# Cross-attention over projected values in 32x64 tiles, in a six-layer decoder on one core

## The chip, the cores and the metric

One Trainium2 chip, one of its cores. The metric is the device time of the whole kernel in microseconds, the median of the runs. All data is fp32.

## The reference

Three short cross-attention blocks come first (L0, L1, L2) and are not touched here. Then come six decoder layers over x (8 batches x 112 tokens x 256) with a context of 8 x 375 x 128, 16 heads of 64 columns:

```python
H, D = 16, 64
def _mha(s, t, kv_w, q_w, o_w, o_b, mask):
    k, v = jnp.split(s @ kv_w, 2, axis=-1)
    q = t @ q_w
    k, v, q = (_heads(k), _heads(v), _heads(q))
    scores = jnp.einsum('bhqd,bhkd->bhqk', q, k) * D ** (-0.5)
    scores = jnp.where(mask[:, None] == 0, jnp.float32(-1000000000.0), scores)
    attn = jax.nn.softmax(scores, axis=-1)
    o = jnp.einsum('bhqk,bhkd->bhqd', attn, v)
    return o.transpose(0, 2, 1, 3).reshape(...) @ o_w + o_b
def step(t, p):
    tn = _ln(t, norm_g, norm_b)
    t = _mha(tn, tn, skv, sq, sow, sob, tgt_mask) + t      # self-attention
    tn = _ln(t, norm_g, norm_b)
    t = _mha(src, tn, ckv, cq, cow, cob, src_mask) + t     # cross-attention; src is the context
    tn = _ln(t, pg, pb)
    return t + (jax.nn.relu(tn @ w1 + b1) @ w2 + b2)
```

## The kernel before

The decoder works on pairs of batches: 6 layers x 4 pairs = 24 iterations (`it`), each with 2 x 112 = 224 tokens (T2). Every engine has its own program; semaphores join them. TensorE's order is written out by hand: an iteration holds this pair's cross-attention and feed-forward, and the next pair's self-attention, woven in. PSUM has eight banks of 512 columns, each with one name: proj0, proj1, score0, score1, tr0, tr1, sum0, sum1. `fill` waits until a bank is evicted, `done` says that it is full. ScalarE takes proj0, tr0 and sum0; VectorE takes proj1, tr1 and sum1.

One iteration on TensorE. (1) The next tokens' self-attention values in four parts (`values`, 6 matmuls of 512 columns each): part 0, then the self-attention's output rows of this pair (`out_rows`), parts 1 and 2 as cover for the residual and the layer norm, then the transposed normed tokens (`normed`), part 3. (2) Cross-attention folds keys into queries: `c_q` gives queries, `c_kT` (L1052) turns each head's query into 128 context columns, and ScalarE and VectorE split it into a high and a low part (`qc_high`, `qc_low`, 128 x 2 batches x 1792 rows; a row is a head and a token). (3) The loop over t: 28 tiles of 128 rows (NT; 14 for each batch). Each has three matmuls `score` against the context's parts; VectorE takes the maximum (L1758), ScalarE the exponential (L1182), VectorE the reciprocal (L1767), Pool the product (L677), and VectorE transposes 32x32 blocks (L1776) three tiles later, into `pT`. Keys and queries of the next self-attention stand at steps KEY_STEPS and QUERY_STEPS.

(4) The sums (L1094). After each seven tiles (a half, m = 0 to 3) the transposed probabilities multiply the raw context `ctx4`. A 32x32 transposition leaves key k of block j in partition 32g + k for the rows of quarter g of each tile, so the four quarters g are four row strips of 32, each with its own bank: 12 blocks j x 4 quarters, each 32 rows x 128 columns of weights by 224 moving columns. They come in three pieces in the t loop, and for the last half in one block behind it.

(5) The summed contexts, evicted into `cT`, go through `c_v` head by head (L1115: 16 matmuls, 64 output partitions each, 224 columns), are evicted to `oT`, and go to the output rows with `c_o`. (6) The feed-forward and the rest of the next self-attention.

At its start an iteration loads `ctx4` for the next pair in 12 transfers behind the cross-attention's output rows; the context transposed, `ctxT`, stays in SBUF for all pairs, masked once in front of the decoder. `w_vq_parts` holds first the value weights of the self-attention, then the query weights: Pool starts the second load when the four value parts are done.

Of the kernel before, what the change touches and what calls it, by code (L numbers as in the profile page):

```python
# [38 lines left out]
def attention_layers(nc, x, ctx_nat, ctx_tr, self_mask, ctx_mask, front, dec, out):  # L39
# [45 lines left out]
    QC = {"proj0": V2, "proj1": 1 + V2, "tr0": 0, "tr1": 0}  # L85
    QC_LAST = {"proj0": 0, "proj1": 1, "tr0": 0, "tr1": 0}
# [4 lines left out]
    CV_FILLS = HALF // 2  # L91
    CA_OUT = Q_END + CV_FILLS
# [15 lines left out]
    PIECES = 3  # L108
    assert ROWS % P == 0 and TB % (HALVES // NB) == 0 and KB % PIECES == 0 and HT * P == ROWS // 2


    DUOS = SG // 2
    KEY_STEPS = {t: c for c, t in enumerate((1, 2, 3, 4, 6, 7, 9, 10))}
    QUERY_STEPS = {t: c for c, t in enumerate((14, 16, 17, 19, 21, 23, NT, NT + 2))}
    SUM_STEPS = {HT * m + t: (m, i) for m in range(HALVES - 1) for i, t in enumerate((11, 13, 15))}
    SUM_STEPS.update({NT + 4 + i: (HALVES - 1, i) for i in range(PIECES)})
    TAKE_STEPS = {HT * m + 16: m for m in range(HALVES - 2)}
    SCORE_0 = NT + 1
    END = NT + 4 + PIECES
    SUM_Q = 2  # L120
    SUM_BANKS = ("sum0", "sum1", "tr0", "tr1")
    BEFORE_SUMS = {"sum0": 1 + HALF, "sum1": 1 + HALF, "tr0": QC_FILLS, "tr1": QC_FILLS}
    MAIN = {"proj0": V2 + QC_FILLS + HC + CV_FILLS + 1 + FC // 2 + 1, "proj1": FF_OUT + 1, "score0": (SG + NT) // 2,
            "score1": (SG + NT) // 2, "tr0": QC_FILLS + HALVES + SG // 2, "tr1": QC_FILLS + HALVES + SG // 2,
# [9 lines left out]
    class Place:  # L134


        def __init__(self, part, it=0):
            self.part, self.it, self.n = part, it, {}
            self.self_0 = NT if part == 2 else 0
            self.tr_0 = QC_FILLS + HALVES if part == 2 else 0  # L140
# [39 lines left out]
    with scope:  # L180
# [9 lines left out]
        def sem(name):  # L190
# [7 lines left out]
        ctxT = sb("ctxT", [P, B * S2])  # L198
        ctx4 = sb("ctx4", [P, NB, KB, C])
# [36 lines left out]
        cT = qcT  # L236
# [4 lines left out]
        pT = sb("pT", [P, 2, HT, S2B])  # L241
        probT = pT[0:KR, 0, :, :].rearrange("p t k -> p (t k)")[:, 0:2 * KJ * G * S]\
            .rearrange("p (n j s) -> p n j s", n=2, j=KJ)
        tnT_next_full = pT[:, 1, HT - 2:HT, :].rearrange("p t k -> p (t k)")[:, 0:EK * T2].rearrange("p (k t) -> p k t", k=EK)
# [4 lines left out]
        rtotal = sb("rtotal", [P, G * SG + NT])  # L249
# [5 lines left out]
        def heads(a, first):  # L255

            return a.rearrange("p b (h s) -> p h b s", h=H)[:, first:first + G - 1:2]

        def context_rows(m, g):

            b, first = m // (HALVES // NB), m % (HALVES // NB) * HT * P
            return cT[:, b, first:first + HT * P].rearrange("p (t q) -> p t q", q=P)[:, :, g * R:(g + 1) * R]
# [11 lines left out]
        pT_rest = pT[:, 1, :, :].rearrange("p t k -> p (t k)")  # L274
# [6 lines left out]
        def by_batch(a):  # L281
# [13 lines left out]
        fctxN = [ctx4[0:KR, :, :, :].rearrange("p b j c -> p (b j c)")[:, u * NB * KJ * C:(u + 1) * NB * KJ * C]  # L295
                 .rearrange("p (b j c) -> p b j c", b=NB, j=KJ) for u in range(NU)]
        fcmask = [a[:, u % 2 * NB * S2:(u % 2 + 1) * NB * S2].bitcast(i32).rearrange("p (b s) -> p b s", b=NB)
                  for u, a in enumerate((co_flat, co_flat, pT_rest, pT_rest))]
# [23 lines left out]
        fmask_loaded = sem("fmask_loaded")  # L322
# [36 lines left out]
        CTX_DMAS = GROUPS * (NB + 1)  # L359
# [6 lines left out]
        def _(sp):  # L366
# [3 lines left out]
            def load_pair_fmask(u):  # L370
                sp.dma_start(fcmask[u], ctx_mask[ds(u * NB, NB)].partition_broadcast(P)).then_inc(fmask_loaded, 16)

            def load_pair_ctx4(p):
                whole = KB - 1
                for g in range(GROUPS):
                    for b in range(NB):
                        sp.dma_start(ctx4[g * R:(g + 1) * R, b, 0:whole, :],
                                     ctx_nat[ds(p * NB + b, 1), 0:whole * R].rearrange("o (j k) c -> k (o j) c", k=R))\
                            .then_inc(ctx_loaded, 16)
                    sp.dma_start(ctx4[g * R:g * R + KEYS[whole], :, whole, :],  # L380
                                 ctx_nat[ds(p * NB, NB), whole * R:S2].rearrange("b k c -> k b c")).then_inc(ctx_loaded, 16)
# [43 lines left out]
            def load_c_q_o(l):  # L425
                sp.dma_start(c_q[:, :, :], chunks(dec["ca_q"], l)).then_inc(loaded["c_q"], 16)
                sp.dma_start(c_o[:, :, :], chunks(dec["ca_ow"], l)).then_inc(loaded["c_o"], 16)
# [46 lines left out]
            for u in range(NU):  # L474
                load_pair_fmask(u)
# [19 lines left out]
            load_pair_ctx4(0)  # L495
# [3 lines left out]
            for it in range(L * PAIRS):  # L499
# [32 lines left out]
                sp.wait_ge(ready["proj1"], at.at("proj1", CA_OUT + 1))  # L532
                load_pair_cmask(next_p)
                load_pair_ctx4(next_p)
# [15 lines left out]
        def _(pool):  # L550
# [92 lines left out]
            for l in range(L):  # L643
                for p in range(PAIRS):
# [9 lines left out]
                    pool.wait_ge(ctx_masked, PAIRS)  # L654
                    whole = ctxT[:, ds(p * (NB * S2), NB * S2)].rearrange("p (b s) -> p b s", b=NB)
# [13 lines left out]
                    if it < LAST:  # L669
                        pool.wait_ge(ready["proj1"], at.at("proj1", SA_OUT + 1 + V2))  # L670
                        load_parts(it + 1, "sa_q", "w_q")
# [1219 lines left out]
```

## Time and profile before

| | |
|---|---|
| Median of 3 runs | 2777.88 us (2776.84 to 2779.40) |
| Span of the profiled execution | 2771.0 us |
| TensorE busy, matmuls | 2720.3 us (98%), 24290 records |
| TensorE busy, weight loads | 2285.8 us (82%) |
| VectorE / ScalarE / GpSimd busy | 1695.6 / 1272.8 / 1171.6 us |
| The sums, L1094 | 500.4 us busy, 9216 records |

The profile is of one execution. A matmul in fp32 stands in it as two records (two passes), each with a weight load. Matmuls overlap in the array and their ends are modelled, so the distance from start to start says more than a duration.

### The profile page before, as it was taken

The page shows a single profiled execution, that of the slowest core. Times are in us where ns is not written, and L with a number is a line of the kernel's source. Part 1 is how long each engine was busy: PE and PEld are TensorE (multiplying, and loading weights), DVE is VectorE, ACT ScalarE, POOL GpSimd, SP SyncE. Part 2 cuts the span into 40 slices and gives each one's busy share as a digit, 9 for nine tenths or more (in the row PEclk, how much of TensorE's full clock was granted, in tenths as well). Part 3 has the DMA queues.
Part 4 walks back from the last instruction along what each step waited for, and adds up shares of the span by engine and source line. Part 5 has one row for each costly group of instructions (what it writes and reads, how often), then busy time and mean ns, then how long its engine had stood idle before and what let it go on. Part 6 is the DMA issues. An engine that isn't in the chain of part 4 may idle for free.

```text
span 2771.0 us, 64393 instructions
## 1 busy us (share of the span) xinstructions
PE 2720.3 (98%) x24290; PEld 2285.8 (82%) x24290; DVE 1695.6 (61%) x6361; ACT 1272.8 (46%) x4171; POOL 1171.6 (42%) x1452
## 2 busy tenths in 40 slices
PE   8889999999999999999999999999999999999998
PEld 7768888888888888888888888888888888888876
DVE  3547656656566566576565665665765665656655
ACT  3335445444454454454454444544544544445443
POOL 2434544444445245444344354443454443334423
PEclk9999999999999999999999999999999999999999
DMA  6363433444433435435336245336343344333230
GB/s 203 122 200 101 148 109 121 140 115 158 140 92 138 140 90 187 125 110 161 91 111 196 79 140 164 91 111 190 103 149 107 114 140 113 114 97 90 97 93 5
DMA packets 178841, 346.00 MB, mean 125 GB/s; under 512 B 18333, under 2 KB 142822, under 8 KB 169446
## 3 DMA queue, kind: packets, MB, share of 16 engines
q1 hardware_dynamic: 168454, 195.08, 24.4%
q0 software_dynamic: 10080, 146.81, 14.5%
q8 instruction: 195, 3.19, 0.5%
q14 instruction: 112, 0.92, 0.1%
HBM read 303.18 MB, written 38.67 MB: 123 GB/s over the span
## 4 chain that ended last, share of the span: by engine, by line
PE 85%; POOL 7%; DVE 5%; issue 2%; DMA 1%; ACT 1%; DVEq 0%; SPq 0%; POOLq 0%; ACTq 0%
PE proj L727 19%; PE sum L1094 16%; PE score L727 14%; PE proj L747 8%; PE sum L727 6%; PE sum L747 5%; PE score L940 3%; PE proj L1115 3%; PE sum L964 3%; PE tr L951 2%; POOL rstd L624 2%; PE proj L1052 2%; PE tr L1052 1%; POOL stage_parts L590 1%; PE tr L1094 1%
## 5 line engine op out<-in xcount | busy, mean ns | idle before, releaser
L677 POOL TENSOR_TENSOR prob<-prob,rtotal 128x375 f32<-128x375 f32 x672 | 544.7, 813 | 569.4 <-DVE rtotal L1767 567.2
L1182 ACT ACTIVATE prob<-prob,negmax 128x375 f32<-128x375 f32 (+1 forms) x686 | 418.6, 610 | 390.5 <-DVE negmax L1758 370.0
L1094 PE MATMUL sum<-pT,ctx 32*128 32x224 f32 (+1 forms) x4608 | 500.4, 358 | 1.1 <-DVE qcT L1748 1.1
L1094 PE MATMUL tr<-pT,ctx 32*128 32x224 f32 (+1 forms) x4608 | 500.3, 358 | 0.0
L1094 PEld LDWEIGHTS sum<-pT,ctx 32*128 32x128 f32 (+1 forms) x4608 | 417.2, 185 | 53.5 <-issue 46.1
L1758 DVE CUSTOM_DVE_ANT_0 prob<-score,cbias 128x375 f32<-128x375 f32 x672 | 358.1, 533 | 135.3 <-PE score L727 128.9
L1094 PEld LDWEIGHTS tr<-pT,ctx 32*128 32x128 f32 (+1 forms) x4608 | 417.1, 185 | 0.0
L1776 DVE STREAM_TRANSPOSE pT<-prob 128x384 f32<-128x384 f32 x672 | 373.2, 558 | 0.9 <-POOL prob L677 0.6
L727 PE MATMUL score<-ctx_parts,qc_high 128*128 128x376 f32 x1344 | 369.3, 356 | 3.4 <-DVE negmax L1758 3.4
L631 POOL TENSOR_TENSOR prob<-prob,rtotal 112x448 f32<-112x448 f32 x192 | 178.8, 932 | 398.9 <-DVE rtotal L1622 398.9
L1279 ACT ACTIVATE prob<-prob,negmax 112x112 f32<-112x112 f32 x768 | 287.5, 377 | 82.9 <-DVE negmax L1640 80.3
L727 PEld LDWEIGHTS score<-ctx_parts,qc_high 128*128 128x128 f32 x1344 | 209.3, 189 | 69.4 <-issue 47.6
L727 PE MATMUL score<-ctx_parts,qc_low 128*128 128x376 f32 x672 | 224.9, 335 | 0.0
L1286 ACT ACTIVATE v<-proj 112x512 f32<-112x512 f32 x48 | 28.7, 597 | 342.4 <-PE proj L727 342.4
L1640 DVE CUSTOM_DVE_ANT_0 prob<-score,sbias 112x112 f32<-112x112 f32 x768 | 160.1, 270 | 33.7 <-PE score L940 33.7
L727 PE MATMUL proj<-tnT,w_kf 128*128 128x224 f32 x768 | 164.7, 363 | 1.9 <-DVE tnT L1808 0.8
L727 PE MATMUL sum<-tnT,c_q 128*128 128x224 f32 x768 | 162.7, 360 | 1.1 <-ACT tnT L1261 1.1
L727 PEld LDWEIGHTS sum<-tnT,c_q 128*128 128x128 f32 x768 | 136.8, 189 | 22.3 <-issue 19.5
L727 PEld LDWEIGHTS proj<-tnT,w_kf 128*128 128x128 f32 x768 | 135.4, 189 | 17.9 <-issue 6.5
L1279 ACT ACTIVATION_READ_ACCUMULATOR prob<-prob,negmax 112x1 f32 x768 | 145.2, 189 | 0.0
L1182 ACT ACTIVATION_READ_ACCUMULATOR prob<-prob,negmax 128x1 f32 (+1 forms) x686 | 128.5, 187 | 0.0
L727 PEld LDWEIGHTS score<-ctx_parts,qc_low 128*128 128x128 f32 x672 | 126.2, 188 | 0.0
(308 smaller groups left out, 5164.1 us busy)
## 6 DMA issues: line engine op xcount, KB each, us to landing
w_vq_parts<-sa_v_parts POOLq DMA_DIRECT2D x24, 2048.0 KB, 8.3
w_kf<-ff_w SPq DMA_DIRECT2D x48, 1024.0 KB, 6.9
w_kf_parts<-sa_k_parts POOLq DMA_DIRECT2D x23, 2048.0 KB, 9.1
w_vq_parts<-sa_q_parts POOLq DMA_DIRECT2D x23, 2048.0 KB, 8.9
ctx<-ctx SPq DMA_DIRECT2D x192, 176.0 KB
stage<-sa_kv SPq DMA_DIRECT2D x24, 512.0 KB, 3.8
sa_v_parts<-stage_parts SPq DMA_DIRECT2D x12, 1024.0 KB, 5.1
sa_q_parts<-stage_parts SPq DMA_DIRECT2D x12, 1024.0 KB, 4.3
```

Source lines behind the costliest of these rows:

```text
L631: pool.tensor_tensor(pr, pr, rtotal[0:S, G * g:G * g + G].unsqueeze(2).broadcast_to([S, G, S]), ALU.mult)\
L677: pool.tensor_tensor(row, row, rtotal[:, G * SG + i:G * SG + i + 1].broadcast_to([P, S2]), ALU.mult).then_inc(prob_ready, 1)
L727: ins = pe.matmul(bank[0:w.shape[1], 0:m.shape[1]], w, m, start=k == 0, stop=k == len(weights) - 1)
L747: ins = pe.matmul(bank[0:S, col:col + E], a, w, start=k == 0, stop=k == len(terms) - 1)
L940: ins = pe.matmul(banks[f"score{h}"][0:S, n * S:(n + 1) * S], qT[rows, c + n, b * S:(b + 1) * S], kT[rows, c + n, b * S:(b + 1) * S], star ...
L964: ins = pe.matmul(bank[h * D:(h + 1) * D, n * S:(n + 1) * S], v[:, b, col:col + D], probT[0:S, h, duo % 2, n * S:(n + 1) * S], start=True, ...
L1094: ins = pe.matmul(bank[:, 0:HT * R], ctx4[keys_of, m // (HALVES // NB), j, :], pT[keys_of, m % 2, :, j * R:(j + 1) * R], start=j == 0, sto ...
L1182: act.activation(o, i, ACT.Exp, bias=negmax[0:rows, col:col + 1], scale=scale, accum_out=total[0:rows, col:col + 1]).then_inc(exp_ready, 1)
L1279: ins = act.activation(row, row, ACT.Exp, bias=negmax[0:S, col:col + 1], scale=-1.0, accum_out=total[0:S, col:col + 1])
L1640: ins = dve.tensor_tensor_reduce(out=prob[0:S, k % PROBS, h * S:(h + 1) * S], in0=banks[name][0:S, h * S:(h + 1) * S], in1=sbias[:, g // G ...
L1758: dve.tensor_tensor_reduce(out=prob[:, t % PROBS, 0:S2], in0=banks[name][:, 0:S2], in1=cbias[:, t // TB, :], scale=-SCALE, scalar=3.4e38, ...
L1776: dve.transpose(pT[:, m % 2, i % HT, :], prob[:, i % PROBS, 0:S2B]).then_inc(turned, 1)
```

## The change

The context is first projected to values, and the probabilities then sum these.

- `context_values`: for each batch and each block j of 32 keys, four matmuls (g = 0 to 3) with the 32 raw context columns as weights (128 rows x 32 columns) and 256 columns of `c_v` moving, into the four quarters of 32 output partitions. Two blocks fill a bank; 12 units go through proj0 and tr0, all evicted by ScalarE to `vctx`. They stand behind the self-attention's output rows, where value parts 1 and 2 were.
- Quarter g of `vctx` holds the values of four heads, `group_values(g)`. The query rows are ordered anew (`rows_of`), so that quarter g of the tiles of a half holds two heads' rows (a head pair) of its own.
- `context_sums`: for each block j, each head a of the pair and each quarter g one matmul of 32 rows x 64 weight columns by 112 moving columns; the head's 64 outputs land in one half of the bank's partitions. The result is the attention output itself: evicted to `oT`, 112 columns for each bank. The sums of a half come in one block, at steps 11, 18 and 25, the last one behind the output rows of the first batch.
- The products with `c_v` behind the loop, and their evictions, are gone. `context_out` makes the output rows of one batch.
- Value part 1 stands behind the normed tokens, parts 2 and 3 at steps 2 and 4; the queries' weights are loaded behind part 3 (Pool, at tile 4). All queries are in the loop.
- The transposed raw context of a pair is loaded in one transfer into the second half of `pT`, behind the output rows; VectorE masks a copy at the start of each iteration, and Pool splits that. `ctx4`, its 12 transfers and the masking in front of the decoder are gone. `pT` is laid out by block: a transposition writes 32 columns in each of 12 places.
- `c_o` is loaded in four transfers, with its rows in the new order; the reciprocals are written in place.

```diff
+    VALUE_STEPS = {2: 2, 4: 3}
+    KEY_STEPS = {t: c for c, t in enumerate((1, 3, 5, 6, 7, 8, 9, 10))}
+    QUERY_STEPS = {t: c for c, t in enumerate((14, 15, 16, 17, 20, 21, 23, 26))}
+    SUM_STEPS = {HT * m + 11: m for m in range(HALVES - 1)}
+    TAKE_STEPS = {t + 2: m for t, m in SUM_STEPS.items()}
...
+        def rows_of(a, c):
+            return a.rearrange("p b (m t g i) -> p m g b t i", m=HALVES // NB, t=HT, g=GROUPS)[:, c // GROUPS, c % GROUPS]
+        def group_values(g):
+            return c_v[:, :].rearrange("p (m y a e d) -> p y e m a d", m=HALVES // NB, y=2, a=HG2, e=2)[:, g // 2, g % 2]
...
-                load_pair_ctx4(next_p)
+                load_pair_raw(next_p)
...
                     for i in range(NT):
+                        if i == max(VALUE_STEPS) and it < LAST:
+                            pool.wait_ge(ready["proj1"], at.at("proj1", VALUES_END))
+                            load_parts(it + 1, "sa_q", "w_q")
...
+            def context_values(at):
+                for unit in range(CTX_UNITS):
+                    bank = fill(at, CTX_BANKS[unit % 2])
+                    for n in range(CTX_UNIT):
+                        b, j = unit // (KB // CTX_UNIT), unit % (KB // CTX_UNIT) * CTX_UNIT + n
+                        for g in range(GROUPS):
+                            ins = pe.matmul(bank[g * R:g * R + KEYS[j], n * HG * D:(n + 1) * HG * D],
+                                            ctx_raw[:, b, j * R:j * R + KEYS[j]], group_values(g), start=True, stop=True)
+                    done(ins, CTX_BANKS[unit % 2])
+            def context_sums(at, m):
+                b, first = m // (HALVES // NB), m % (HALVES // NB) * HG2
+                pe.wait_ge(turned, at.at("turned", HT * (m + 1)))
+                sum_banks = [fill(at, name) for name in SUM_BANKS]
+                for j in range(KB):
+                    for a in range(HG2):
+                        for g, (name, bank) in enumerate(zip(SUM_BANKS, sum_banks)):
+                            keys_of = slice(g * R, g * R + KEYS[j])
+                            ins = pe.matmul(bank[a * D:(a + 1) * D, 0:S], vctx[keys_of, b, j, (first + a) * D:(first + a + 1) * D],
+                                            pT[keys_of, m % 2, j, a * S:(a + 1) * S], start=j == 0, stop=j == KB - 1)
+                            if j == KB - 1 and a == HG2 - 1:
+                                done(ins, name)
+            def context_out(at, b, name):
+                for bank in SUM_BANKS:
+                    pe.wait_ge(taken[bank], at.emptied(bank, BEFORE_SUMS[bank] + (b + 1) * (HALVES // NB)))
+                out_rows(at, [oT[:, c, :] for c in range(HC)], [c_o[:, c, :] for c in range(HC)],
+                         slots=("proj1", "sum1"), batches=(b,))
...
-                        values(at, (1, 2))
+                    context_values(at)
                     normed(at, 0, "sum0")
                     if not final:
-                        values(at, (3,))
+                        values(at, (1,))
...
                         if t in SUM_STEPS:
+                            context_sums(at, SUM_STEPS[t])
+                    if not final:
+                        emptied(at, "proj0", "proj1")
+                        self_scores(at, 0)
+                    context_out(at, 0, "proj1")
+                    context_sums(at, HALVES - 1)
                     if not final:
                         self_scores(at, 1)
+                    context_out(at, 1, "sum1")
...
+                    for unit in range(CTX_UNITS):
+                        b, j = unit // (KB // CTX_UNIT), unit % (KB // CTX_UNIT) * CTX_UNIT
+                        name = CTX_BANKS[unit % 2]
+                        bank = filled(at, name)
+                        copy(vctx[:, b, j:j + CTX_UNIT, :].rearrange("p j n -> p (j n)"), bank[:, :]).then_inc(taken[name], 1)
...
+                    dve.scalar_tensor_tensor(masked_flat, cmask[:, :, :].rearrange("p b s -> p (b s)"), 0.0, raw_flat,
+                                             ALU.not_equal, ALU.mult).then_inc(ctx_masked, 1)
...
-                            dve.transpose(pT[:, m % 2, i % HT, :], prob[:, i % PROBS, 0:S2B]).then_inc(turned, 1)
+                            dve.transpose(pT[:, m % 2, :, i % HT * R:(i % HT + 1) * R], prob[:, i % PROBS, 0:S2B]).then_inc(turned, 1)
```

## Rows read from the trace of the kernel before

**Rows 1.** The page: busy us of each engine, its share of the span, instructions.

```profile
PE 2720.3 (98%) x24290; PEld 2285.8 (82%) x24290; DVE 1695.6 (61%) x6361; ACT 1272.8 (46%) x4171; POOL 1171.6 (42%) x1452
```

**Rows 2.** Busy time by stage of iteration 12, with granted clock, DMA share, GB/s.

```profile
1484.77:1508.18 23.41, 23.34 (x126) 18.62 (x125) 9.61 (x22) 6.17 (x14) 14.13 (x14) 1.00 0.78 280
1508.18:1550.64 42.46, 42.46 (x464) 37.30 (x462) 34.97 (x127) 24.13 (x71) 22.72 (x28) 1.00 0.22 75
1550.64:1568.57 17.93, 17.93 (x202) 14.80 (x199) 8.79 (x47) 8.34 (x38) 5.04 (x7) 1.00 0.33 119
1568.57:1593.02 24.45, 24.08 (x201) 19.92 (x199) 14.33 (x62) 12.33 (x45) 7.56 (x12) 1.00 0.43 84
```

**Rows 3.** Timeline of TensorE, a piece of the sums: start us, duration us, count.

```profile
1520.56 0.46 PE L1094 MATMUL sum<-pT,ctx 32*128 32x224 f32 x2
1520.57 0.46 PE L1094 MATMUL tr<-pT,ctx 32*128 32x224 f32 x2
1520.85 0.35 PE L1094 MATMUL sum<-pT,ctx 32*128 32x224 f32 x2
...
1521.04 0.35 PE L1094 MATMUL sum<-pT,ctx 32*128 32x224 f32 x2
...
1522.28 0.61 PE L727 MATMUL score<-ctx_parts,qc_high 128*128 128x376 f32 x2
```

**Rows 4.** Timeline of TensorE: value products, self scores, output rows, self-attention sums.

```profile
1557.23 3.45 PE L1115 MATMUL proj<-qcT,c_v 128*64 128x224 f32 x32
1560.60 1.04 PE L940 MATMUL score<-kT,before_low 64*112 64x112 f32 x16
1561.58 3.71 PE L747 MATMUL sum<-c_o,oT 128*112 128x256 f32 x16
1565.12 3.62 PE L747 MATMUL proj<-c_o,oT 128*112 128x256 f32 x16
...
1570.75 0.99 PE L964 MATMUL sum<-pT,v 112*64 112x112 f32 x16
1571.67 0.41 PE L1134 MATMUL proj<-ident,qcT 112*128 112x112 f32 x2
```

**Rows 5.** Timeline of TensorE: a value part; a query projection between two scores.

```profile
1494.55 1.09 PE L727 MATMUL proj<-w_vq_parts,tnT_next_high 128*112 128x512 f32 x4
...
1495.94 0.84 PE L900 MATMUL sum<-ident,qcT 112*128 112x112 f32 x4
...
1541.58 0.60 PE L727 MATMUL proj<-tnT_next_high,w_vq_parts 128*128 128x224 f32 x4
...
1542.24 0.52 PE L727 MATMUL score<-ctx_parts,qc_high 128*128 128x376 f32 x2
...
1542.77 0.50 PE L727 MATMUL score<-ctx_parts,qc_high 128*128 128x376 f32 x2
```

**Rows 6.** Timeline: the end of value part 0 and its eviction.

```profile
1485.78 0.63 PE L727 MATMUL proj<-w_vq_parts,tnT_next_low 128*112 128x512 f32 x2
...
1486.45 0.60 ACT L1286 ACTIVATE v<-proj 112x512 f32<-112x512 f32 x1 [5.58 <-PE proj L727]
```

**Rows 7.** Timeline of VectorE in the loop, without and with an eviction.

```profile
1515.72 0.51 DVE L1758 CUSTOM_DVE_ANT_0 prob<-score,cbias 128x375 f32<-128x375 f32 x1
...
1516.72 0.51 DVE L1758 CUSTOM_DVE_ANT_0 prob<-score,cbias 128x375 f32<-128x375 f32 x1
...
1517.72 0.35 DVE L1607 COPY kT<-proj 128x224 f32<-128x224 f32 x1
1518.00 0.53 DVE L1758 CUSTOM_DVE_ANT_0 prob<-score,cbias 128x375 f32<-128x375 f32 x1
```

**Rows 8.** The page's DMA issues: KB each, median us to landing.

```profile
w_vq_parts<-sa_q_parts POOLq DMA_DIRECT2D x23, 2048.0 KB, 8.9
```

**Rows 9.** Timeline of TensorE in the last iteration; in brackets idle time and releaser.

```profile
2685.35 0.41 PE L900 MATMUL sum<-ident,qcT 112*128 112x112 f32 x2 [2.54 <-DVE qcT L1454]
...
2698.75 0.60 PE L727 MATMUL score<-ctx_parts,qc_high 128*128 128x376 f32 x2 [0.29 <-DVE negmax L1758]
```

More of the change, by code:

```diff
@@ L368, in load_pair_x, with load_pair_raw @@
                 sp.dma_start(ftw[u][:, :, :], x[ds(u * NB, NB)].rearrange("b s e -> s b e")).then_inc(x_loaded, 16)
[L370 to L381, printed above, removed]
+            def load_pair_raw(p):
+                sp.dma_start(raw_flat, ctx_tr[:, ds(p * NB * S2, NB * S2)]).then_inc(raw_loaded, 16)
             def load_pair_ctx(u):
@@ L682, in _ @@
                     if it < LAST:
-                        for g in range(3):
+                        for g in range(2):
                             normalise_group(at, g)
@@ L728, in project, with out_rows @@
                 done(ins, name)
-            def out_rows(at, stationary, weights, written=0, slots=("proj1",), between=None):
+            def out_rows(at, stationary, weights, written=0, slots=("proj1",), between=None, batches=range(NB)):
                 counts = dict(at.n)
-                for b in range(NB):
+                for b in batches:
                     if between and b == 1:
@@ L1368, in _ @@
                         softmax_row(at, t, row, row, -1.0, G * SG + t)
+                        if VALUE_STEPS.get(t, 1) % 2 == 0 and not final:
+                            values(at, VALUE_STEPS[t] // V2)
                         if KEY_STEPS.get(t, 1) % 2 == 0 and not final:
@@ L1694, in _ @@
             at.check()
-            for u in range(NU // 2, NU):
-                masked_context(u)
             for l in range(L):
@@ L1775, in _ @@
                             dve.wait_ge(prob_ready, at.at("prob", i + 1))
-                            dve.transpose(pT[:, m % 2, i % HT, :], prob[:, i % PROBS, 0:S2B]).then_inc(turned, 1)
+                            dve.transpose(pT[:, m % 2, :, i % HT * R:(i % HT + 1) * R], prob[:, i % PROBS, 0:S2B]).then_inc(turned, 1)
+                        if VALUE_STEPS.get(t, 0) % 2 == 1 and not final:
+                            values(at, VALUE_STEPS[t] // V2)
                         if KEY_STEPS.get(t, 0) % 2 == 1 and not final:
@@ L1780, in _ @@
                             queries(at, QUERY_STEPS[t])
-                    contexts(2)
                     if not final:
```

231 lines of the change are left out of this document (83 added, 148 removed).

## Prediction

> **What bounds the kernel now.** I read the page first: TensorE is busy for 98% of the span, VectorE for 61% [rows 1]. So a change pays what it takes off TensorE's own stream, unless another engine then comes last. Next I cut one of the 24 iterations (it = 12) into stages [rows 2]: the start up to the first score (23.4 us), the score phase (42.5 us), the end of cross-attention (17.9 us), the feed-forward (24.5 us): 108.25 us. TensorE has no gap in the middle two; VectorE is busy 35.0 of the score phase's 42.5 us, and is the next one to watch.
>
> Then the timeline of TensorE, where starts tell more than busy times. A matmul in fp32 has two records, one for each pass. In the sums the passes start in waves of four, one for each 32-row strip: two records at 1520.56 and two at 1520.57, and the next waves 0.19 us apart [rows 3]. The first gap of a piece is 0.29, so an entry costs 0.10. The value products ran two column halves at once: 32 passes in 3.37 us, or 0.19 for a pair [rows 4]. The self-attention sums (112 rows x 64 columns, 112 moving columns) took 0.92 us for 16 passes: eight waves of about 0.096 and an entry [rows 4].
>
> **What the change takes off TensorE, per iteration.** The sums: nine pieces of 1.72 us [rows 3] with 0.10 of entry, 16.4 us, and the last half in one block, 24 waves x 0.19 + 0.2 = 4.7 us. The value products: 3.4 us [rows 4]. Together 24.5 us.
>
> **What it adds.** First the sums as 32x64 tiles. A half has 12 x 2 x 4 = 96 matmuls, 192 passes, of 112 columns. With eight tiles at work (four row strips by two column halves) that is 24 waves. No row shows eight at once. Bounds: 0.096 us a wave, since the pass of 112 columns in [rows 4] sets that whatever the tiles do; 0.19 if only four run. I take 0.096: row strips overlap [rows 3], column halves overlap [rows 4], and starts in different strips are about 0.01 us apart for two [rows 3], so eight starts need some 0.06 us. Four halves: 4 x (24 x 0.096 + 0.2) = 10.0 us. A rule that speaks against it: the Trainium skill (TensorE: Matmul & The Clock Gate, "Wait — 56ns, not 53.3ns?") says that matmul starts never come closer than about 25 ns; eight of them would make a wave of 0.20 us and a kernel of some 2970 us, which is the upper end of rival B. The rows show closer starts in different strips, so here the trace does not agree with it.
>
> Second the projected values (`context_values`): 2 x 12 x 4 = 96 matmuls of 256 columns, each 32 output partitions wide, in four column quarters. A pass of 256 columns costs 3.54 us / 16, or 0.216 without the entry (output rows of cross-attention [rows 4]). With four at once: 48 waves x 0.216 + 0.2 = 10.6 us. Bounds: that, and 21 us if only pairs overlap as in [rows 4]. I take 10.6, as halves overlap fully and nothing in the rows favours a limit at two.
>
> The moved parts: value projections 2 and 3 go from the start into the score phase, at no change (1.39 us each [rows 5]). A score costs 0.53 and a query or key projection 0.66 in the stream [rows 5]. From the first score to the first sum, 1508.18 to 1520.56, stand twelve scores, eight projections and an entry, 11.7 us of work in 12.4: the 0.7 lost to VectorE gets 2.8 us more TensorE work to hide in, and I count half of it. Two query projections no longer stand between pieces of the sums, where each had two entries of 0.1 and more: together about -0.9.
>
> TensorE alone: -24.5 + 10.6 + 10.0 - 0.9 = **-4.8 us** an iteration.
>
> **Waits that come in.** (1) Banks of the projected values. Twelve units of 512 columns go through two banks, all evicted by ScalarE, at 0.60 us each. An eviction starts 0.04 us after the modelled end of the last pass, which itself lasts 0.4 (two passes, 0.22 apart, in 0.63) [rows 6], and I allow 0.15 until TensorE goes on. So a bank comes back 0.40 + 0.04 + 0.60 + 0.15 = 1.19 us after the last pass started; three more waves and a first weight load make 0.71: 1.90 us for two units, 0.95 each, against 4 x 0.216 = 0.864 on TensorE. The first two find their banks free: 10 x 0.086 = **+0.9 us**. Lower bound 0.
>
> (2) VectorE in the score phase. A step (maximum, reciprocal, transposition) takes 1.00 us when it is saturated, 1.28 with one eviction of 224 columns [rows 7]. TensorE's step is 0.53 with a score alone, 1.19 with a projection. Phase by phase: from sum 0 to sum 1 TensorE has 7 x 0.53 + 4 x 0.66 + 0.1 = 6.4 us; VectorE, which starts 0.75 later (first score and its latency), must get to transposition 13: 5 x 1.00 + 0.38 (two evictions of contexts) + 0.28 = 5.7, ends at 6.5. Wait 0.1. From sum 1 to sum 2 TensorE has 5.7, VectorE again ends at 6.5: wait 0.75. After sum 2 two scores and a projection are 1.8 us on TensorE, but self-attention's first scores need the score banks free: VectorE has maximum 26, transposition 23, a query, two contexts and maximum 27, done at 3.0: wait 1.2. Together **+2.0 us**. In the kernel before, half of each sum hid this: VectorE had idled there. Lower bound 0; upper some 4, if the transpositions, which now write 32 columns in each of twelve places, get slower by a tenth of a microsecond; the rows don't show such a one, and I leave them at what they take.
>
> (3) The last half no longer waits for transpositions: 1.0 us of self scores and 3.5 us of output rows [rows 4] stand in front of it, against VectorE's four last transpositions, each about half of its step [rows 7]. The last evictions have self scores 1 in front. About 0.
>
> (4) Queries' weights. They now load behind value 3, about 7.5 us into the score phase; 8.9 us to land [rows 8] ends at 17, the first query comes at 19. The feed-forward's weights start at 16 and share the queues for one us. 0, bound 1 us.
>
> (5) At the start, masking is 0.8 us more on VectorE, and Pool's split waits for it, under 4.9 us of value and output projection. The raw context is one transfer in place of twelve. The longer filler (10.6 in place of 2.8 us) covers the layer norm whole. 0.
>
> Iteration: -4.8 + 0.9 + 2.0 = **-1.9 us**. 23 of them: -44. The last has no next tokens. There TensorE idles 2.54 us in front of the second normed tokens [rows 9], and I allow 1.2 behind them, which the projected values fill: +10.6 - 3.7 = +6.9; behind the scores, the last sum (-2.4), the value products (-3.4) and about 2.2 us of waits for evictions and transpositions go, and some 3 us of the other sums in a phase that VectorE paces: 11, so -4 in all. Sum: **-48 us**, 2771 -> 2723 span. The runs shown lie 6 to 8 us above that span (2776.84 to 2779.40), so about 2730 us. A difference under 0.2% (5.6 us) can't be told from none here.
>
> **Rivals.**
> A. VectorE and the banks don't hold TensorE up (TensorE alone decides): -4.8 x 23 - 5 = -115, so 2663 us. For it: VectorE is free 7.5 us in the score phase. Against it: the last iteration, where scores follow each other without projections, already shows TensorE waiting for VectorE's maxima, 0.29 us at the third score [rows 9].
> B. Slower: the eight-tile waves. The sums have 4 x 24 x 24 = 2304 waves, so each 0.01 us more in one costs 23 us, and the gain is gone at 0.117 us. Four at a time, or starts that can't be issued at that rate (16 instructions a wave, where no row has more than eight in 0.19 us): 0.19 us, +217, 2947 us. In between, at 0.14, 2831 us. For it: nothing in the rows runs at that rate for long. Against: the spacing in [rows 3].
> C. The column quarters go two at a time: +10.4 x 24 = +250, 2980 us. For it: no row has four column tiles.
> D. VectorE's lag is twice what I have (a slower strided transposition, or lateness carried from step to step): +2.0 x 24, 2778 us, no change.
>
> **How the numbers follow.** Forecast 0.53 (2690 to 2765), A 0.16, B 0.16 (half of it under 2840), C 0.06, D 0.09. Faster takes the forecast, A and a little of D: 0.71. No change 0.05, slower 0.24. The range takes A's time and the smaller half of B: 2655 to 2840; beyond it lie some 0.15.
>
> **What would show it.** In the profile after: starts of sum passes in waves of eight, about 0.096 apart (A, B); `vctx` units about 0.95 apart (0.86 for A, 1.7 for C); the stretch from an iteration's start to its first score 32 us, from there to self scores 0 38 us, the end of cross-attention 11.6; TensorE idle on VectorE's maxima in front of self scores 0, about 1 us. Most likely error: a small difference of large terms, so 0.02 us in a wave of the sums or of the values moves the answer by as much as the forecast itself.

## The result, and the profile after

The changed kernel takes 3011.06 us (median of four runs, 3000.15 to 3012.43) where the kernel before took 2777.36 beside it: a ratio of 1.083, 95% interval 1.081 to 1.085. It is slower by 234 us; 2730 was forecast.

Rows of the page after: TensorE's busy time and instructions, the idle time in front of some groups, and the queue that brings instructions. Each is read beside [rows 1].

```profile
PE 2750.7 (91%) x37346; PEld 2229.9 (74%) x37346; DVE 1647.3 (55%) x6333; ACT 1389.6 (46%) x4411; POOL 1174.3 (39%) x1452
...
q8 instruction: 297, 4.87, 0.7%
...
PE 75%; DVE 13%; issue 7%; POOL 2%; ACT 2%; DMA 0%; DVEq 0%; SPq 0%; POOLq 0%; ACTq 0%
...
L945 PE MATMUL tr<-pT,vctx 32*64 32x112 f32 (+1 forms) x9216 | 286.7, 266 | 51.9 <-issue 51.9
...
L945 PE MATMUL sum<-pT,vctx 32*64 32x112 f32 (+1 forms) x9216 | 282.0, 265 | 50.0 <-issue 49.3
```

TensorE went from 98% busy to 91%, with half as many matmul records again (24290 before), and the largest idle time stands in front of the new sums, released by nothing that the profile shows: "issue". The instruction queue moved 297 packets; before it was 195:

```profile
q8 instruction: 195, 3.19, 0.5%
```

The stages of iteration 12, read beside [rows 2]: start to first score, scores, end of cross-attention, feed-forward (columns as there).

```profile
1619.89:1651.16 31.27, 31.27 (x306) 21.52 (x304) 9.80 (x22) 12.64 (x25) 13.76 (x13) 1.00 0.50 176
1651.16:1695.63 44.47, 39.61 (x771) 35.02 (x769) 33.38 (x127) 23.70 (x73) 21.68 (x27) 1.00 0.28 97
1695.63:1714.30 18.67, 15.04 (x257) 12.15 (x258) 7.50 (x46) 7.24 (x36) 5.65 (x8) 0.82 0.32 114
1714.30:1739.09 24.79, 24.16 (x202) 19.94 (x200) 14.99 (x62) 12.31 (x45) 8.46 (x13) 1.00 0.14 37
```

The start is as forecast (32 us said, 31.3 found). The scores were to take 38 us and took 44.5, the end of cross-attention 11.6 and took 18.7, and there the granted clock is 0.82. The mean period of an iteration went from 108.18 to 118.25 us: +10.1 where -1.9 was forecast. It is not steady either: before, the stretch from the first to the last score was 37.9 us in 22 of 23 iterations; after, it runs from 41.7 to 50.0.

Now the sums themselves. First TensorE's timeline at the head of sum 0, where nothing disturbs it, beside [rows 3].

```profile
1667.72 0.31 PE L945 MATMUL sum<-pT,vctx 32*64 32x112 f32 x2
1667.73 0.31 PE L945 MATMUL tr<-pT,vctx 32*64 32x112 f32 x2
1667.74 0.31 PE L945 MATMUL sum<-pT,vctx 32*64 32x112 f32 x2
1667.76 0.31 PE L945 MATMUL tr<-pT,vctx 32*64 32x112 f32 x2
1667.86 0.26 PE L945 MATMUL sum<-pT,vctx 32*64 32x112 f32 x2
...
1667.96 0.26 PE L945 MATMUL sum<-pT,vctx 32*64 32x112 f32 x2
...
1668.06 0.26 PE L945 MATMUL sum<-pT,vctx 32*64 32x112 f32 x2
```

Eight passes start within 0.04 us and the next eight 0.10 us on: eight tiles do overlap, as forecast. Further down the waves fray a little. Of the 96 blocks of 192 passes, 45 run through without a gap of 0.2 us, and their last pass starts 2.54 us (median) after the first: 13.3 ns a pass, a wave of 0.106.

The other blocks break. This is the last half of the same iteration: its passes up to the break, and the ones behind it, with the idle time in brackets.

```profile
1702.19 0.28 PE L945 MATMUL sum<-pT,vctx 32*64 32x112 f32 x3
1702.22 0.30 PE L945 MATMUL tr<-pT,vctx 32*64 32x112 f32 x2
...
1706.14 0.45 PE L945 MATMUL sum<-pT,vctx 32*64 32x112 f32 x2 [3.63 <-issue]
...
1706.39 0.39 PE L945 MATMUL sum<-pT,vctx 32*64 32x112 f32 x2
...
1706.57 0.39 PE L945 MATMUL sum<-pT,vctx 32*64 32x112 f32 x2
```

TensorE stops in the middle of one accumulation, with its operands and banks ready, for 3.6 us; then the waves come 0.18 to 0.25 us apart, not 0.10, for the granted clock has fallen to its half level meanwhile. What it waited for is in the DMA queues. Two stretches of the queue view: the first 1.5 us of the break, and the next 1.1 us.

```profile
q0 software_dynamic: 38, 0.62, 99.1%
```

```profile
q0 software_dynamic: 24, 0.18, 43.6%
q8 instruction: 1, 0.02, 5.6%
```

At first only q0 moves, with the value parts' weight transfer, issued 5.0 us before the break and still under way; then one packet of q8 passes, of 16,384 bytes, and TensorE goes on 1.3 us after its end. The times of all such packets, read from the trace beside the starts of TensorE's records (a weight load and a matmul for each pass):

- 297 packets went with 74,692 records, 251 to a packet, or 256.3 when TensorE's 1416 semaphore and drain records are counted too; the breaks below give the same step. So a packet holds 256 instructions; a sum of 96 matmuls is 384 of them, a packet and a half, in 2.54 us.
- The kernel before never had two packets closer than 5.86 us. After, 38 follow within 4 us and none within 3.33: 256 instructions in 3.33 us is the most that the queue gave, 77 a microsecond, where a sum takes 150.
- Outside the front (what comes ahead of the decoder) there are 67 breaks, stretches of over 0.7 us between two starts of TensorE, that end 1.2 to 1.8 us after the end of such a packet: 148 us from start to start. None before. 58 of them, 138 us, begin at the same place modulo 256 records, whatever line of the program stands there: sum, score, self-attention score, output row. At each of the 58, TensorE stands at record 256 m + 193 (all its records counted, within two) and goes on after the end of packet m: it is the next packet each time. The other nine have a releaser of their own, a maximum or the eviction of a value bank, and end near a packet by chance.
- They are of two sorts. In 41, of 0.7 to 2 us, the packet had started before TensorE stopped. The other 26 are longer, up to 4.6 us, 93 us together; in 21 of these the packet starts only 0.3 to 2.1 us after the break began, with a weight transfer of 2 MB still under way that was issued 2 to 7 us before the break: the feed-forward's (two of 1 MB, at sum 0) or the value parts' (at the last half).
- TensorE spent 139 us with work at the half clock level, where the kernel before had 15: the clock falls at 25 of the 26 long breaks and at one of the short ones. If work takes twice the time there, that costs (139 - 15) / 2 = 62 us, an estimate.

The rule of the Trainium skill (Runtime: NRT & Kernel Launch, "Instruction fetch mechanics") names the block, 16 KiB or 256 instructions that the sequencer fetches by its own DMA queue, and calls the cost of crossing into a new one "mostly hidden". The trace agrees with the block (packets of 16,384 bytes, 256.3 records). On the cost it agrees in the kernel before (no break) and not here, 138 us.

TensorE's other waits after, in total, times and longest:

```profile
PE score L964 <- DVE negmax L1741: 30.3, 23, 1.4
PE proj L719 <- ACT kT L1280: 24.9, 23, 1.1
PE score L719 <- DVE negmax L1741: 20.4, 74, 2.3
PE proj L719 <- DVE kT L1592: 10.2, 23, 0.4
...
PE proj L1128 <- DVE qcT L1448: 8.4, 24, 2.5
```

In the kernel before no projection waits for `kT`. Its rows for a score's maximum and for the feed-forward's tokens:

```profile
PE score L727 <- DVE negmax L1758: 3.4, 12, 0.5
...
PE proj L1134 <- DVE qcT L1454: 1.8, 1, 1.8
```

The maxima hold TensorE up by 50.7 us, about what was forecast (48). The two `kT` rows, 35 us, were forecast at nothing: value parts 2 and 3 are sent into the bank that the key projection one step before has just filled, and its eviction stands behind an exponential on ScalarE, or a maximum and a transposition on VectorE. The last row is the wait for the normed tokens of the feed-forward, 6.6 us more than before, which was forecast at nothing too.

### The profile page after: what moved, and what is told of

Its sections match the earlier page's. It is cut to its first block, busy times and chain, and to the rows that moved or that the text cites. A ratio compares the mean times of both kernels' runs of the same rounds, so it can differ in the third digit from the quotient of the medians.

```text
span 3009.5 us, 90491 instructions
## 1 busy us (share of the span) xinstructions
PE 2750.7 (91%) x37346; PEld 2229.9 (74%) x37346; DVE 1647.3 (55%) x6333; ACT 1389.6 (46%) x4411; POOL 1174.3 (39%) x1452
## 3 DMA queue, kind: packets, MB, share of 16 engines
q0 software_dynamic: 10080, 146.81, 13.3%
## 4 chain that ended last, share of the span: by engine, by line
PE 75%; DVE 13%; issue 7%; POOL 2%; ACT 2%; DMA 0%; DVEq 0%; SPq 0%; POOLq 0%; ACTq 0%
PE proj L719 17%; PE proj L739 9%; PE score L719 9%; PE sum L739 7%; PE sum L719 6%; PE sum L945 5%; PE proj L932 4%; PE tr L932 4%; PE tr L945 4%; DVE prob L1741 3%; PE score L964 3%; DVE pT L1759 2%; PE sum L988 2%; PE proj L1075 2%; POOL rstd L615 1%
## 5 line engine op out<-in xcount | busy, mean ns | idle before, releaser
L667 POOL TENSOR_TENSOR prob<-prob,total 128x375 f32<-128x375 f32 x672 | 544.3, 811 | 935.7 <-DVE total L1750 934.6
L719 PE MATMUL score<-ctx_parts,qc_high 128*128 128x376 f32 x1344 | 380.1, 365 | 25.0 <-DVE negmax L1741 20.4
L945 PE MATMUL tr<-pT,vctx 32*64 32x112 f32 (+1 forms) x9216 | 286.7, 266 | 51.9 <-issue 51.9
L622 POOL TENSOR_TENSOR prob<-prob,total 112x448 f32<-112x448 f32 x192 | 179.2, 934 | 380.6 <-DVE total L1607 380.6
L945 PE MATMUL sum<-pT,vctx 32*64 32x112 f32 (+1 forms) x9216 | 282.0, 265 | 50.0 <-issue 49.3
L945 PEld LDWEIGHTS sum<-pT,vctx 32*64 32x64 f32 (+1 forms) x9216 | 249.9, 131 | 86.9 <-issue 79.4
L945 PEld LDWEIGHTS tr<-pT,vctx 32*64 32x64 f32 (+1 forms) x9216 | 251.1, 131 | 51.6 <-issue 51.6
L1167 ACT ACTIVATE vctx<-proj 128x512 f32<-128x512 f32 x144 | 86.0, 597 | 221.5 <-PE proj L932 221.5
L1592 DVE COPY v<-proj 112x512 f32<-112x512 f32 x48 | 33.2, 692 | 233.5 <-PE proj L719 233.5
L932 PE MATMUL proj<-c_v,pT 128*32 128x256 f32 x2304 | 154.2, 385 | 0.0
L932 PE MATMUL tr<-c_v,pT 128*32 128x256 f32 (+1 forms) x2304 | 150.8, 379 | 0.0
```

The lines of the kernel that those rows point to most:

```text
L622: pool.tensor_tensor(pr, pr, rtotal[0:S, G * g:G * g + G].unsqueeze(2).broadcast_to([S, G, S]), ALU.mult)\
L667: pool.tensor_tensor(row, row, rtotal[:, G * SG + i:G * SG + i + 1].broadcast_to([P, S2]), ALU.mult).then_inc(prob_ready, 1)
L719: ins = pe.matmul(bank[0:w.shape[1], 0:m.shape[1]], w, m, start=k == 0, stop=k == len(weights) - 1)
L932: ins = pe.matmul(bank[g * R:g * R + KEYS[j], n * HG * D:(n + 1) * HG * D], ctx_raw[:, b, j * R:j * R + KEYS[j]], group_values(g), start=T ...
L945: ins = pe.matmul(bank[a * D:(a + 1) * D, 0:S], vctx[keys_of, b, j, (first + a) * D:(first + a + 1) * D], pT[keys_of, m % 2, j, a * S:(a + ...
```

## The experiments

The theory (S in the expectations): instructions arrive at most 256 in 3.33 us, and a dense block of 384 runs dry; transfers issued just then make it worse (C). Rivals: narrow tiles are slow in themselves (D); waits for banks or maxima (V). Medians of four or more runs; the kernel before, beside them, took 2778 to 2779 us. A break in the table is one that ends 1.0 to 1.8 us behind an instruction packet; "fixed place" has those that begin at record 193 modulo 256, to within two, the same place in all kernels. They are the ones that only the supply explains.

| kernel | us | ratio to before (95%) | breaks, us | fixed place, us | over 2 us | busy at half clock, us |
|---|---|---|---|---|---|---|
| before | 2777 | 1 | 0 | 0 | 0 | 15 |
| after | 3011 | 1.083 (1.081-1.085) | 67, 148 | 58, 138 | 26 | 139 |
| sums in pieces | 2873.5 | 1.034 (1.033-1.036) | 21, 52 | 18, 49 | 12 | 81 |
| transfers moved | 2916.3 | 1.049 (1.047-1.051) | 57, 83 | 51, 77 | 3 | 45 |
| half the instructions | 2800.8 | 1.008 (1.007-1.010) | 7, 7 | 0 | 0 | 18 |
| value parts at 1 and 3 | 2905.7 | 1.046 (1.045-1.048) | 58, 112 | 56, 109 | 13 | 71 |
| pieces + transfers | 2824.3 | 1.017 (1.015-1.018) | 17, 22 | 13, 19 | 1 | 35 |
| the same + value parts | 2774.2 | 0.999 (0.998-1.000) | 15, 21 | 15, 21 | 0 | 24 |
| the kernel at 2774.2 + last half in 3 | 2823.5 | 1.017 (1.015-1.018) | 18, 18 | 6, 8 | 0 | 26 |
| the kernel at 2774.2 + last half in 2 | 2794.1 | 1.006 (1.004-1.007) | 18, 18 | 10, 12 | 1 | 26 |
| half the instructions + value parts | 2742.7 | 0.988 (0.986-0.989) | 3, 3 | 0 | 0 | 15 |
| before, sums cut in two | 2793.1 | 1.006 (1.004-1.007) | 9, 16 | 9, 16 | 4 | 29 |
| before, sums cut in four | 3271.5 | 1.177 (1.174-1.180) | 76, 176 | 76, 176 | 41 | 213 |

**Half the instructions, the same work on the array.**

```diff
-                    for a in range(HG2):
+                    for a in (j % 2,):
...
-  bank[a * D:(a + 1) * D, 0:S], ..., pT[keys_of, m % 2, j, a * S:(a + 1) * S], start=j == 0, stop=j == KB - 1
+  bank[a * D:(a + 1) * D, 0:2 * S], ..., pT[keys_of, m % 2, j, 0:2 * S], start=j < 2, stop=j >= KB - 2
```

> The changed kernel with half the sum matmuls, each over twice the columns: a row block of keys is multiplied for one head pair's half only, with 224 moving columns in place of 112 (so half of the products are left out and others put in their place; the result is not the reference's). Same tiles, same banks, same time on the array, half the instructions: 192 in 2.5 us. Theory S: no gap behind a fetch is left, 148 us go and some 65 of half clock: about 2800 us. Rival D (narrow tiles on the array or in dispatch by column): about 3011 us. Theory C alone (transfers delay whatever fetch there is): between, above 2880, since fetches still fall beside the transfers.

2800.8 us. The kernel leaves out half of the products of the sums and has others in their place, so its result is not the reference's. The tiles, banks, evictions and transfers are those of the changed kernel, and the feed-forward's transfer still falls beside sum 0; the number of instructions differs, and the columns of each, and 210 us go. No break at the fixed place is left: of the seven in the table four are waits for a value bank and three for a maximum. A sum takes 2.18 us from its first to its last start, all 96 alike; that is about 0.097 us for 112 columns of a wave, so the slower waves of 0.106 are gone too, some 20 of the 210 us. The stages of iteration 12, with the columns as above:

```profile
1498.75:1530.02 31.27, 31.27 (x307) 21.51 (x305) 9.79 (x22) 12.65 (x25) 13.77 (x13) 1.00 0.48 176
1530.02:1571.67 41.65, 38.03 (x482) 33.18 (x481) 33.35 (x127) 23.70 (x73) 21.72 (x27) 1.00 0.30 103
1571.67:1583.26 11.59, 11.59 (x161) 9.43 (x162) 7.50 (x46) 6.18 (x31) 4.93 (x8) 1.00 0.51 182
```

The end of cross-attention is 11.6 us, to the tenth what was forecast, at full clock; the score phase takes 41.7 where 38 was forecast. Theory C without S is out: with few instructions the same transfers make no break.

**The kernel before with more instructions.** Each sum matmul is cut by output columns, into four of 32x32 or two of 32x64. Nothing else changes.

```diff
-                                    ins = pe.matmul(bank[:, 0:HT * R], ctx4[keys_of, m // (HALVES // NB), j, :], ...
+                                    for a in range(GROUPS):
+                                        ins = pe.matmul(bank[a * R:(a + 1) * R, 0:HT * R],
+                                                        ctx4[keys_of, m // (HALVES // NB), j, a * R:(a + 1) * R], ...
```

> The kernel before with each sum matmul of 32x128 by 224 cut into four of 32x32 by 224, one for each column quarter: the same products, the same time on the array if sixteen tiles overlap, four times the instructions (3072 in place of 768 an iteration in the sums: 256 in a piece of 1.72 us). Theory S: a piece can't run faster than a fetch of 3.3 us, so up to 1.6 us for each of twelve pieces, less what is buffered, and half clock behind it: +8 to +16 us an iteration, 2970 to 3160 us. Rival D' (only the 32x64 tiles by 112 columns are slow, instructions cost nothing): 2777 us. If sixteen tiles don't overlap, the starts of the waves show it, apart from gaps behind fetches.

3271.5 us, 493 more, above the range given. The waits name it:

```profile
PE tr L1095 <- issue: 79.0, 40, 4.8
PE sum L1095 <- issue: 66.2, 39, 4.0
```

76 breaks are 176 us, and the half clock (213 - 15) / 2 = 99. The rest is another effect. A piece that runs through takes 2.20 us from its first to its last start, and 1.45 in the kernel before: 0.75 us more, twelve pieces' worth an iteration, 24 times, is 216 us. Together 491, in part an estimate, as the last half's sum never ran through. So sixteen tiles start 17.3 ns apart at best where the array alone would allow 11.9 (0.19 / 16). Whether the supply or the order of the passes sets that, this run doesn't tell; part of rival D' holds at sixteen tiles.

> The kernel before with each sum matmul of 32x128 cut into two of 32x64, 224 columns as before: twice the instructions in the sums, 128 in a piece of 1.72 us, which is just the rate of one fetch of 256 in 3.4 us, with scores and projections between the pieces. Theory S: a threshold, not a price per instruction: no gap behind a fetch and 2777 to 2795 us, where the fourfold cut cost 493 us. If each instruction has a price of its own, a third of the added instructions costs a third: about 2940 us.

2793.1 us: 15 more, for twice the instructions in the sums. A piece takes 1.42 us (1.45 before), so the price isn't one for each instruction. Nine breaks are left where none was expected, all at the fixed place; four over 2 us. Most of that time (11.4 us) stands in front of the value products, which follow the last half's sum, now 384 instructions in 4.5 us. The threshold is real, but not as sharp as it was put.

**Sums in pieces.**

```diff
-    SUM_STEPS = {HT * m + 11: m for m in range(HALVES - 1)}
-    TAKE_STEPS = {t + 2: m for t, m in SUM_STEPS.items()}
+    SUM_STEPS = {t: (m, i) for m, ts in enumerate(((11, 13, 15), (18, 20, 22), (25, 26, 27))) for i, t in enumerate(ts)}
+    TAKE_STEPS = {16: 0, 23: 1, 28: 2}
```

> The changed kernel with its first three sums cut into three pieces of 32 matmuls each, spread over scores and projections (steps 11, 13, 15; 18, 20, 22; 25, 26, 27); the last half stays one block. Theory S (TensorE's instructions arrive 256 at a time, at best one such fetch every 3.33 us in the changed kernel's trace, and a block of 384 instructions in 2.5 us runs dry): sums 0 and 1 no longer run dry, sum 2 and the last half still do. Of the 148 us of gaps that end 1.2 to 1.7 us behind a fetch about half go, and with them some 35 us at half clock: 2900 us. Rival D (the narrow tiles are slow in themselves, by order or dispatch): nothing goes, and 6 more entries of 0.1 us an iteration add 14: 3025 us.

2873.5 us. The breaks in the score phase nearly vanish (sum 2, which was expected to keep its own, lost them too); twelve long ones in the last half stay. It is 27 us less than expected. What nobody had counted on is that the wait for the maximum before self-attention's first scores is gone (30.3 us), and 17 of the 20.4 before scores: pieces give VectorE time that one block doesn't. That these waits are the whole 27 us isn't shown.

**Transfers moved.** The feed-forward's two loads go behind sum 0 and sum 1, the value parts' behind the last half; Pool issues the latter behind the products of self-attention's first heads, no longer ahead of them.

```diff
-                load_ff(l)
+                sp.wait_ge(ready["sum1"], at.at("sum1", BEFORE_SUMS["sum1"] + 1))
+                sp.dma_start(f_1[:, :, :], chunks(dec["ff_w1"], l)).then_inc(loaded["f_1"], 16)
+                sp.wait_ge(ready["sum1"], at.at("sum1", BEFORE_SUMS["sum1"] + 2))
+                sp.dma_start(f_2[:, :, :], chunks(dec["ff_w2"], l)).then_inc(loaded["f_2"], 16)
...
-                        pool.wait_ge(ready["proj1"], at.at("proj1", Q_END))
+                        pool.wait_ge(ready["sum1"], at.at("sum1", BEFORE_SUMS["sum1"] + HALVES))
                         load_parts(it + 2, "sa_v", "w_v")
```

> The changed kernel with three weight transfers moved off the sums: the two feed-forward loads of 1 MB go behind sum 0 and sum 1, the load of the value parts behind the last half. Theory C (the long gaps of 2.7 to 4.6 us, 24 of them, are fetches of instructions that start late behind a bulk transfer just issued): the long gaps shrink to the 1 to 1.8 us of the others, 24 x 2.4 = 58 us, and with them most of the half clock behind them, some 50: about 2905 us, with 40 or so gaps of 1 to 1.8 us left. If the transfers have no part in it: 3011 us.

2916.3 us. Breaks over 2 us fall from 26 to 3, work at half clock from 139 to 45 us, and the number of breaks hardly at all (57). The instructions run out as often, but their fetch isn't late.

> Both the pieces of the first experiment and the moved transfers of the second, in one kernel. Pieces alone left 21 gaps behind fetches, 51.5 us, of which 12 over 2 us, all in the last half behind the load of the value parts. Theory S with C: those 12 shrink by 2 us each and most of the half clock goes (80.9 busy us at half clock to about 30, half of the difference): 2873 - 24 - 25, about 2824 us. If the transfers matter only for blocks that collide with the feed-forward load: 2873 us.

2824.3 us, as expected, with one break over 2 us. The two effects overlap: 137 us alone and 95 alone, 187 together, since the long breaks at sum 0, ten of them, go with either edit (none is left with pieces, one with the transfers moved).

**Value parts.**

```diff
-    VALUE_STEPS = {2: 2, 4: 3}
-    KEY_STEPS = {t: c for c, t in enumerate((1, 3, 5, 6, 7, 8, 9, 10))}
+    VALUE_STEPS = {1: 2, 3: 3}
+    KEY_STEPS = {t: c for c, t in enumerate((4, 5, 6, 7, 8, 9, 10, 12))}
```

> The changed kernel with value parts 2 and 3 at steps 1 and 3 of the scores and the eight key projections at 4 to 10 and 12, so that no value part follows a key projection into the same bank. Theory V (the 1.09 and 0.44 us an iteration that TensorE waits there for the banks are real cost): 23 x 1.5 = 35 us go, 2976 us. Rival W (VectorE or the fetches would hold TensorE up by as much anyway, the wait only moves): 3011 us, with longer waits for the maxima.

2905.7 us: 105 less, three times what the waits are worth. The edit does two things. The `kT` waits are gone, and the last key is two steps later, behind sum 0's step, so the feed-forward's load is issued behind sum 0: of the thirteen long breaks that are left, twelve are in the last half. This run alone can't price the waits.

> The same with the value parts at steps 1 and 3 as in the experiment on the values. Theory V: 35 us less than the kernel without it, about 2790 us; W: no less, 2824.

2774.2 us, 50 less than without it (35 was expected), where both kernels have the loads moved, so here the move of the load has no part. It is level with the kernel before within 0.2%.

> The kernel with half the sum matmuls over twice the columns (half of the products left out and others in their place, so the result is not the reference's), and the value parts at steps 1 and 3. No supply gap is left and no value bank is waited for: what stays is the change's own account on TensorE and VectorE's maxima. Theory V: 35 us under the 2801 us of the wide kernel, 2766 us. If the wait only moves to the maxima: 2800 us. The prediction's own sum without its wait for instructions was 2730 us.

2742.7 us, 58 less than with the value parts as they were (35 was expected): the waits of 35 us, 7 at the maxima, and some 16 that no row names. This kernel too leaves out half of the products. What TensorE still waits for most:

```profile
PE score L964 <- DVE negmax L1741: 31.4, 23, 1.4
PE score L719 <- DVE negmax L1741: 15.4, 65, 0.6
```

46.8 us of maxima, where the prediction had 2.0 x 24 = 48. With a supply that suffices, waves as fast as forecast and the value parts put right, this kernel comes within 13 us of the 2730 forecast. Its start is 31.3 us in iteration 12 and its score phase 39.3, where 32 and 38 were forecast, so single terms miss by more than the sum shows.

**The last half in pieces.** Both build on the kernel at 2774 us. Three pieces, the first in front of the output rows of batch 0 (the diff), or two, both behind them.

```diff
+                    context_sums(at, HALVES - 1, (0,))
                     context_out(at, 0, "proj1")
-                    context_sums(at, HALVES - 1)
+                    context_sums(at, HALVES - 1, (1,))
                     if not final:
                         self_scores(at, 1)
+                    context_sums(at, HALVES - 1, (2,))
```

> The same again, with the last half's sum in three pieces too: before the output rows of batch 0, behind them, and behind self-attention's second scores. Theory S: the gaps behind fetches that are left in the last half (some 0.5 us an iteration) go, and nothing is late: 8 to 15 us less than the kernel without it, about 2778 us, level with the kernel before. Rival: a piece in front of the output rows waits for VectorE's last transpositions, at up to 1 us an iteration: 2800 us.

2823.5 us, the rival's side, and 23 us beyond its price. The waits:

```profile
PE sum L952 <- DVE pT L1770: 28.1, 24, 2.1
PE sum L742 <- DVE oT L1743: 18.0, 24, 0.8
PE sum L995 <- ACT pT L1177: 13.2, 25, 1.3
```

> The kernel at 2774 us (pieces, moved transfers, value parts at steps 1 and 3) with the last half in two pieces, both behind the output rows of batch 0: two thirds, then self-attention's second scores, then the last third. Nothing of it stands in front of VectorE's transpositions. Theory S: what the fetches still cost the last half goes, about 0.4 us an iteration, against an entry of 0.1 us: 2767 us. Rival: the contexts come out 1 us later to VectorE and the output rows of batch 1 wait for them, as in the kernel with three pieces (0.8 us each): 2790 us.

2794.1 us: the first of these waits is gone, the other two stay (17.6 and 11.9 us). The rival again, at 2794 where it said 2790: the output rows and the self-attention's sums wait for VectorE's and ScalarE's chain behind the contexts. Neither way of spreading the last half's sum was free in this kernel.

## Why the prediction was wrong

By the mean period of an iteration: forecast -1.9 us against before, found +10.1. The runs divide the 12.0 between them. Half the instructions takes off 8.9 (118.25 to 109.31), slower waves included, the value parts 2.4 more (to 106.89, which is -1.3), and 0.6 is left.

- **What the change takes off**, 24.5 us, and **the projected values**, 10.6: right as far as the stages show. The start grew by 7.86 us (31.27 less 23.41) where 10.6 less 2.8 of moved value parts is 7.8, and four column quarters run at once: units start 0.88 and 0.90 us apart (1628.37, 1629.25, 1630.15) against 0.95 forecast. So the bank wait was 0.3 us, not 0.9.
- **The sums as 32x64 tiles**, 10.0 us: this is the step that failed. Its measure, eight tiles in a wave of 0.096, was nearly right: 0.106, so 2.55 in place of 2.30 us a block, +24 us in all. What was missing is that the step costed the array and not the stream that feeds it. It counted passes, and never that 96 matmuls are 384 instructions, in 2.5 us, where a piece before took 64 in 1.72. In its place the runs showed that the stream brings at most 256 instructions in 3.2 to 3.3 us: 58 breaks at packet ends, 138 us, and none in the kernel with half the instructions. The queue that brings them stood on the page before, 195 packets for 48,580 TensorE records, about 250 to a packet, and the trace before had 5.9 us as their closest spacing.
- **Rival B** came near in words ("starts that can't be issued at that rate") and not in mechanism: it priced a slower wave, all the time. The waves were fast, and stopped. Its chance was 0.16, and its price of 2947 us was under the result.
- The rule that matmul starts never come closer than about 25 ns (the Trainium skill, TensorE: Matmul & The Clock Gate, "Wait — 56ns, not 53.3ns?") was weighed and set aside; the trace after bears that out, with starts in different tiles 13.3 ns apart over a whole block. It gave 2970 us, near the truth by luck, as no wave took 0.20 us at full clock. (The prediction calls that the upper end of rival B, whose own sum is 2947.)
- A reading that doesn't come out: 32 passes of the value products in 3.37 us are 0.21 for a pair, not 0.19. Nothing in the sum hangs on it.
- **Moved parts at no change**: wrong by 1.5 us an iteration in waits, 2.2 to 2.4 in effect. The step looked at what value parts cost and hide, not at who had filled their bank one step before, nor at what stands ahead of its eviction on ScalarE.
- **VectorE's lag**, +2.0: right (46.8 us of waits over the iterations, where supply leaves it undisturbed). The transpositions that write 32 columns in twelve places take what they took, 562 ns against 558.
- **Loads**: "query weights: 0" was right. That the feed-forward's and the value parts' transfers meet dense sums wasn't asked. By the packet times and the runs with moved loads they hold up the fetches of instructions: moving them saves 95 us alone (3011 to 2916) and 49 with the sums in pieces (2873 to 2824).
- **The clock** wasn't in the sum: the mean granted clock is 0.974 (0.997 before), and that is the 62 us above, a consequence of the breaks.

Added up from the trace after: 138 us of breaks at the fixed place, 62 of half clock, 24 of slower waves, 35 of value banks, 7 at the feed-forward's tokens; less 14 of bank waits that didn't come. That is 252 of the 286 us between the forecast span (2723) and the found one (3009.5). The other 34 aren't placed; the extra effect of the value parts' steps (some 16 us) may be part of them.

## What to carry to other kernels

Cutting a matmul into narrower tiles multiplies instructions while the array's time stays: count weight loads and passes in each burst and compare with what the instruction queue has been seen to deliver (in this case 256 in 3.3 us), not only with the array. Where a burst is denser than that, spread it over sparser work, keep bulk transfers away from it, and ask of every spread piece which engine it makes wait. When work moves, look for who filled its bank last.

## What the runs showed of the hardware

- TensorE's instructions come in packets of 16,384 bytes for 256 records, at best 3.23 us apart over all these runs (in the run with the value parts at 1 and 3); a packet takes 0.9 to 1.4 us in most cases. In the 58 breaks at the fixed place TensorE goes on 1.2 to 1.6 us after the packet's end.
- With a weight transfer of 2 MB under way, issued 2 to 7 us before, the packet starts up to 2.1 us behind the start of a break; in most short breaks it starts 0.7 to 1.8 us ahead of it. From these, a delay of up to 3 us or so is an estimate. With the transfers moved, 3 breaks over 2 us are left where there were 26.
- Passes of different tiles start 13.3 ns apart for eight tiles of 32x64 (112 columns), and 17.3 for sixteen of 32x32 (224 columns).
- After a break of 3.6 us TensorE's granted clock is at the half level, 1.2 of 2.4 GHz: waves 0.18 to 0.25 us apart in place of 0.10. It fell at 25 of the 26 breaks of over 2 us.
